# First unit's row maxima beside the projection's last pairs; last unit's denominators inverted bank by bank

### What is the reference?

```python
x = x + layernorm(attn(layernorm(x), Wq, Wk, Wv, Wo))   # x: 2 x 1024 x 1024
x = x + layernorm(ffn(layernorm(x), ...))               # inner width 2752
# attn: 32 query heads, 8 key heads, 32 wide
q = q * cos + rotate_half(q) * sin; k = k * cos + rotate_half(k) * sin
scores = einsum('bhgtd,bhkd->bhgtk', qg, k) / sqrt(32)  # causal mask
ctx = einsum('bhgtk,bhkd->bhgtd', softmax(scores), v)
out = ctx @ Wo.T
```

### What was edited?

The units are taken in the order of the batch elements (8 of the first, then 8 of the second). Units 0 and 1 are loaded at pair 10 of the projection, into the memory that held raw weights. The 36 blocks of unit 0's maxima are multiplied and reduced within pairs 15 to 19 (8, 8, 8, 8 and 4), in banks of PSUM that are free there; its maxima are put in order, transposed, copied and stored, and 12 blocks of unit 1 follow behind pair 19. The constants of later stages are computed in front of pair 19's blocks. The wait for the last stores moves into the attention stage, in front of the load of unit 2. For the last unit, VectorE inverts the denominators of each of the four banks straight from PSUM, multiplies, and takes the low half; ScalarE takes the high half. The tail's wait for its constants moves from the start of TensorE's stream to its first transpose. GpSimd's sum of the rotation becomes a difference and a sum of half the size, with a table fewer.

```diff
-FFN_AT, LOAD_Z_AT = (13, 15, 16), (12, 13, 15)
+FFN_AT, LOAD_Z_AT = (4, 9, 14), (3, 8, 13)
...
+UNITS, BB, QB = 2 * KVH, 36, 6
+HB = QB // 2
+NQ = BB // QB
+NQUADS = UNITS * NQ
+MAX_LEAD = NQ + 2
+
+EARLY_BLOCKS, BESIDE_BLOCKS = MAX_LEAD * QB, BB
+
+STORED = 7
+RING, ST_RING, M_RING = 2 * QB, 3, 3
...
+def place_of(u):
+
+    return u // KVH, u % KVH
+
+
+def load_unit(sp, K, u):
+
+    b, r = place_of(u)
+    for row, hl in ((0, 0), (DH, 1), (2 * DH, 0)):
+        src = K.q_dram[hl, r * P:(r + 1) * P, b * T:(b + 1) * T].rearrange("(h d) n -> d h n", h=GQ)
+        sp.dma_start(K.qst[u % 3][row:row + DH, :, :], src).then_inc(K.ld_in[u % 3], 16)
+    for row, hl in ((0, 0), (DH, 0), (2 * DH, 1)):
+        sp.dma_start(K.kst[u % 3][row:row + DH, :], K.k_dram[hl, r * DH:(r + 1) * DH, b * T:(b + 1) * T])\
+            .then_inc(K.ld_in[u % 3], 16)
+
+
+def store_rows(sp, K, u):
+
+    for hl in range(2):
+        sp.dma_start(K.qst[u % 3][96 + hl:97 + hl, :, :], K.mrow[hl * 32:(hl + 1) * 32, :]).then_inc(K.rows_in, 16)
+
+
+def multiply_for_max(nc, pe, K, bank, G):
+
+    u, s = divmod(G, BB)
+    l, kt = tile_of(s), key_tile(s)
+    if s == 0:
+        pe.wait_ge(K.ld_in[u % 3], (u // 3 + 1) * 96)
+    wait(pe, K.m_red, G - M_RING + 1)
+    diagonal = s == base(l)
+    if diagonal:
+        nc.tensor.matmul(bank, K.identb[:], K.maskb[:], start=True, stop=False, skip_group_check=True)
+    for h in range(GQ):
+        last = nc.tensor.matmul(bank[:, h * P:(h + 1) * P], K.qst[u % 3][0:96, h, l * P:(l + 1) * P],
+                                K.kst[u % 3][0:96, kt * P:(kt + 1) * P],
+                                start=not diagonal, stop=True, skip_group_check=True)
+    last.then_inc(K.m_mm, 1)
+
+
+def greatest_of_block(nc, dve, K, bank, G):
+
+    u, s = divmod(G, BB)
+    l = tile_of(s)
+    dve.wait_ge(K.m_mm, G + 1)
+    if s == 0:
+        wait(dve, K.m_all, u)
+    nc.vector.tensor_reduce(K.mpart[:, :, l, s - base(l)], bank.rearrange("p (h c) -> p h c", h=GQ), AX.X, ALU.max)\
+        .then_inc(K.m_red, 1)
...
+def greatest_of_unit(nc, dve, K, u):
+
+    dve.wait_ge(K.m_red, (u + 1) * BB)
+    nc.vector.tensor_reduce(K.negm[:], K.mpart[:].rearrange("p h t k -> p (h t) k"), AX.X, ALU.max, negate=True)\
+        .then_inc(K.m_all, 1)
+    dve.wait_ge(K.m_all, u + 1)
+    wait(dve, K.rows_t, u)
+    nc.vector.tensor_scalar(K.maug[:, 0, :], K.negm[:], 1.0 / MS, None, ALU.mult).then_inc(K.maug_hi, 1)
+    dve.wait_ge(K.maug_hi, u + 1)
+    nc.vector.scalar_tensor_tensor(K.maug[:, 1, :], K.negm[:], 1.0 / MS, K.maug[:, 0, :], ALU.mult, ALU.subtract)\
+        .then_inc(K.maug_ok, 1)
+
+
+def turn_rows(nc, K, bank):
+
+    nc.tensor.transpose(bank.bitcast(F16)[0:2 * GQ * UT, 0:P], K.maug[:].rearrange("p x n -> p (x n)"), K.ident[:])\
+        .then_inc(K.rows_t, 1)
+
+
+def copy_rows(nc, K, bank):
+
+    nc.scalar.activation(K.mrow[:], bank.bitcast(F16)[0:2 * GQ * UT, 0:P], ACT.Copy).then_inc(K.rows_out, 1)
...
+        wraw = K.early[:, 0:2 * NC * GW].rearrange("p (i n) -> p i n", i=2)
+        xin = K.early[:, 2 * NC * GW:].rearrange("p (i n) -> p i n", i=3)
+        spare = K.wos[:].rearrange("p c n -> p (c n)").bitcast(F32)
+        tab = spare[:, 0:2 * T].rearrange("p (x n) -> p x n", x=2)
+        ra, rb = (spare[:, 2 * T + i * 4 * TB:2 * T + (i + 1) * 4 * TB].rearrange("p (k x n) -> p k x n", k=2, x=2)
+                  for i in range(2))
+        rhl = spare[:, 2 * T + 8 * TB:2 * T + 12 * TB].bitcast(F16).rearrange("p (k h x n) -> p k h x n", k=2, h=2, x=2)
...
+        MB = [XP[:, 4 * i:4 * i + 4, :].rearrange("p c q -> p (c q)") for i in range(2)] + [VP[1][:]]
...
+        LAST_PAIR = NTB * NPAIR - 1
+
+        def beside(k):
+
+            n = BESIDE_BLOCKS // NPAIR + 1
+            first = (k - (LAST_PAIR + 1 - NPAIR)) * n
+            return range(first, min(first + n, BESIDE_BLOCKS)) if first >= 0 else range(0)
...
+                if k == 10:
+                    for i in range(2):
+                        sp.wait_ge(r_out[i], 64 * ((STORED + 1 - i) // 2))
+                    sp.wait_ge(w_max, N_GROUPS + N_WO)
+                    sp.wait_ge(lo_pool, N_GROUPS - 1)
+                    load_unit(sp, K, 0)
+                    load_unit(sp, K, 1)
+                if k == LAST_PAIR:
+                    sp.wait_ge(K.rows_out, 1)
+                    store_rows(sp, K, 0)
                 store(k, t, j)
                 if k in LOAD_Z_AT:
                     m = LOAD_Z_AT.index(k)
                     load_z(2 * m)
                     load_z(2 * m + 1)
-            for i in range(2):
-                sp.wait_ge(r_out[i], 64 * NTB * NPAIR // 2)
...
+            pool.wait_ge(const_ok, 9)
+            nc.gpsimd.memset(K.kst01[96:98, :, :], MS).then_inc(const_ok, 1)
+            pool.wait_ge(const_ok, 10)
+            nc.gpsimd.memset(K.mpart[:], MASKED).then_inc(const_ok, 1)
...
-                nc.gpsimd.tensor_tensor(ra[:, k % 2, :, :], ra[:, k % 2, :, :], rb[:, k % 2, :, :], ALU.add)\
-                    .then_inc(r_add, 1)
+                for half, op in ((0, ALU.subtract), (1, ALU.add)):
+                    nc.gpsimd.tensor_tensor(ra[:, k % 2, half, :], ra[:, k % 2, half, :], rb[:, k % 2, 1 - half, :], op)\
+                        .then_inc(r_add, 1)
...
+            def constants():
+                scales(SO, SD + 1, N_GROUPS)
...
+                if k == LAST_PAIR:
+                    constants()
+                if k == LAST_PAIR + 1 - NPAIR:
+                    dve.wait_ge(const_ok, 11)
+                for G in beside(k):
+                    greatest_of_block(nc, dve, K, MB[G % M_RING], G)
+                if k == LAST_PAIR:
+                    greatest_of_unit(nc, dve, K, 0)
                 rotate(k, t)
...
+            for G in range(BESIDE_BLOCKS, EARLY_BLOCKS):
+                greatest_of_block(nc, dve, K, MB[G % M_RING], G)
...
+                if k == LAST_PAIR:
+                    act.wait_ge(K.rows_t, 1)
+                    copy_rows(nc, K, VP[0][:])
                 rotated_high(k)
...
+                blocks = list(beside(k))
+                if k == LAST_PAIR + 1 - NPAIR:
+                    pe.wait_ge(v_out, NT)
                 for half in range(2):
                     for c in range(NC):
+                        if (half * NC + c) % 2 == 1 and blocks:
+                            multiply_for_max(nc, pe, K, MB[blocks[0] % M_RING], blocks.pop(0))
                         for a, b in ((0, 0), (0, 1), (1, 0)):
                             last = nc.tensor.matmul(PR[k % 2][half][:], whl[j + 1][:, a, c, half * P:(half + 1) * P],
                                                     K.xT[:, b, c, t * TB:(t + 1) * TB],
...
+            pe.wait_ge(K.maug_ok, 1)
+            pe.wait_ge(sc_ok, N_GROUPS + 1)
+            turn_rows(nc, K, VP[0][:])
+            for G in range(BESIDE_BLOCKS, EARLY_BLOCKS):
+                multiply_for_max(nc, pe, K, MB[G % M_RING], G)
...
         def context_of(u, half):
-            return K.ctxT[:, :, u % 2, half, u // 2, :]
+            b, r = place_of(u)
+            return K.ctxT[:, :, b, half, r, :]
...
-            load(0)
-            load(1)
+            for i in range(2):
+                sp.wait_ge(K.r_out[i], 64 * NTB * NPAIR // 2)
             load(2)
-            rows(0)
             sp.dma_start(K.wo_raw, wo.rearrange("p (c n) -> p c n", c=NC)).then_inc(wo_in, 16)
-            for u in range(UNITS + 1):
+            for u in range(UNITS):
...
-                if first:
+                if first and bank - 2 < FINAL * 4:
                     wait(pe, den_ok, bank - 1)
-                kt = u % 2 * UT + key_tile(s)
-                v = K.vals[:, kt, u // 2 * DH:(u // 2 + 1) * DH]
+                elif first:
+                    pe.wait_ge(l_cu, bank - 1 - FINAL * 4)
+                b, r = place_of(u)
+                kt = b * UT + key_tile(s)
+                v = K.vals[:, kt, r * DH:(r + 1) * DH]
...
-            for g in range(FIRST, LAST):
...
+            for g in range(LAST):
...
+            def last_high(a):
+                act.wait_ge(l_cu, a + 1)
+                nc.scalar.activation(context_of(FINAL, 0)[:, 2 * a:2 * a + 2, :],
+                                     by_tile(cu[:, FINAL % 2, :])[:, 2 * a:2 * a + 2, :], ACT.Copy).then_inc(l_hi, 1)
...
+            def last_context(a):
+                bank = FINAL * 4 + a
+                dve.wait_ge(av_done, FINAL * BB + base(2 * a + 2))
+                dve.wait_ge(m_all, UNITS)
+                wait(dve, l_cu, a)
+                inverse = mpart[:].rearrange("p h t k -> p (h t k)")
+                nc.vector.reciprocal(inverse, AV[bank % 2][:, 1, :, :].rearrange("p t n -> p (t n)")).then_inc(l_inv, 1)
+                dve.wait_ge(l_inv, a + 1)
+                here = cu[:, FINAL % 2, a * 2 * P:(a + 1) * 2 * P]
+                nc.vector.tensor_tensor(here, AV[bank % 2][:, 0, :, :].rearrange("p t n -> p (t n)"), inverse, ALU.mult)\
+                    .then_inc(l_cu, 1)
```

(137 more changed lines are left out.)

81 lines of the change are left out of this document (16 added, 65 removed).

### What did one profiled run look like?

How to read it: one execution, slowest core, us unless ns; L and a number is a source line. 1 busy time by engine, 2 the same in 40 slices (tenths; PEclk the granted TensorE clock), 3 DMA queues, 4 the chain that set the end, 5 groups by cost and what they waited for, 6 DMA issues and landing times.

```text
span 2427.7 us, 48126 instructions
## 1 busy us (share of the span) xinstructions
PE 2304.6 (95%) x20347; PEld 1275.3 (53%) x20437; DVE 1348.5 (56%) x2069; ACT 856.9 (35%) x1380; POOL 641.8 (26%) x472
## 2 busy tenths in 40 slices
PE   6899959999999996989899999999999999999998
PEld 4445537777777773545344444444444544444443
DVE  6544366676776650777866666666666678100000
ACT  3211106777777773243333333333333222100000
POOL 2523311222222222243243243233233200100000
PEclk9999969999999998999999999999999999999999
DMA  4322132112112102223323323323322476714110
GB/s 173 130 91 63 52 79 89 43 40 54 45 38 55 46 21 63 87 82 104 84 56 84 79 60 80 79 62 77 79 66 61 113 193 148 245 35 128 35 35 35
DMA packets 118390, 193.58 MB, mean 80 GB/s; under 512 B 16352, under 2 KB 83680, under 8 KB 115264
## 3 DMA queue, kind: packets, MB, share of 16 engines
q1 hardware_dynamic: 118176, 190.50, 27.6%
HBM read 139.86 MB, written 50.07 MB: 78 GB/s over the span
## 4 chain that ended last, share of the span: by engine, by line
PE 46%; DVE 2%; SPq 2%; DMA 1%; issue 1%; ACT 0%; DVEq 0%; ACTq 0%
PE d_ps L1176 32%; PE d_ps L1202 14%; SPq L1070 1%; DVE wos L1526 1%; DVE region L1537 1%; DMA d_zn<-in_down_sz 1%; DMA held<-h_rows 0%; SPq L1054 0%; DVE wos L1516 0%; DVE wos L1514 0%; DVE wos L1531 0%; DVE d_o_st L1544 0%; SPq L1047 0%; DVE region L1708 0%; ACT region L1352 0%
## 5 line engine op out<-in xcount | busy, mean ns | idle before, releaser
L811 DVE TENSOR_REDUCE b_mpart<-b_m 128x4 f32<-128x512 f32 x576 | 357.3, 684 | 176.9 <-PE b_m L701 176.8
L1176 PE MATMUL d_ps<-region,d_wc 128*128 128x512 f16 (+1 forms) x1848 | 402.6, 380 | 8.0 <-ACT wos L1303 5.4
L1176 PE MATMUL d_ps<-region,held 128*128 128x512 f16 (+1 forms) x1848 | 400.7, 379 | 0.0
L757 ACT ACTIVATE region<-b_st,k_score 128x512 f32<-128x512 f32 x576 | 349.2, 696 | 89.9 <-PE b_st L688 89.1
L1176 PEld LDWEIGHTS d_ps<-region,d_wc 128*128 128x128 f16 (+1 forms) x1848 | 185.2, 100 | 223.1 <-issue 11.3
L1176 PEld LDWEIGHTS d_ps<-region,held 128*128 128x128 f16 (+1 forms) x1848 | 185.0, 100 | 213.8
L701 PE MATMUL b_m<-b_kst,b_qst 96*128 96x128 f16 x2304 | 230.4, 225 | 30.9 <-DMA b_kst<-k_rows 20.8
L719 PE MATMUL b_av<-region,held 128*32 128x128 f32 x4608 | 233.7, 275 | 0.0
L719 PE MATMUL b_av<-region,b_ones 128*32 128x128 f32 x4608 | 231.4, 273 | 0.0
L688 PE MATMUL b_st<-b_qst,b_kst 98*128 98x512 f16 x576 | 219.7, 386 | 5.6 <-ACT region L757 5.4
L701 PEld LDWEIGHTS b_m<-b_kst,b_qst 96*128 96x128 f16 x2304 | 174.1, 100 | 86.2 <-DVE b_mpart L811 17.9
(11 more groups left out here) (195 smaller groups left out, 2734.5 us busy)
## 6 DMA issues: line engine op xcount, KB each, us to landing
b_qst<-q_rows SPq DMA_DIRECT2D x48, 256.0 KB, 4.2
wos<-in_gu_sz SPq DMA_DIRECT2D x40, 256.0 KB, 6.7
h_rows<-d_xin SPq DMA_DIRECT2D x40, 256.0 KB, 2.6
h_rows<-d_x SPq DMA_DIRECT2D x40, 256.0 KB, 3.0
d_zn<-in_gu_sz SPq DMA_DIRECT2D x36, 256.0 KB, 6.8
a_xin<-in_x SPq DMA_DIRECT2D x16, 512.0 KB, 5.6
q_rows<-a_rhl SPq DMA_DIRECT2D x64, 128.0 KB
region<-den_rows SPq DMA_DIRECT2D x64, 128.0 KB, 2.7
```

The source lines that it names most:

```text
L757: nc.scalar.activation(p32[:, G % RING, :], ST[G % ST_RING][:], ACT.Exp, scale=K.k_score[:, u // 4:u // 4 + 1]).then_inc(exp_done, 1)
L811: nc.vector.tensor_reduce(mpart[:, :, l, s - base(l)], M[G % M_RING][:].rearrange("p (h c) -> p h c", h=GQ), AX.X, ALU.max).then_inc(m_red, 1)
L1176: last = nc.tensor.matmul(bank(e, j)[0:w, :], wc[c % 2][:, j, a, k, 0:w], K.X[:, 4 * b:4 * b + 4, FACTOR[j], x, k, :], start=(j in OPENS a ...
```

### How fast was the old version?

| | |
|---|---|
| the profiled execution's own time | 2429.82 us |
| its span | 2427.7 us |
| TensorE products busy | 2304.6 us (95%) |
| VectorE busy | 1348.5 us (56%) |
| last product of the projection, then the wait for the reloaded heads | ends 313.46 us, 20.8 us |
| VectorE's constants of later stages | 315.77 to 321.60 us |
| VectorE's reduction of one block, mean of 576 | 684 ns |
| reciprocals on VectorE: of 1 element a partition, of 32 | 0.16 us, 0.35 us |
| granted clock 345 to 370 us; 940 to 945, 950 to 960 us | 0.50; 0.62, 0.58 |

### Faster or slower?

Run time went down by 1.7%.

The changed kernel takes 2386.6 us (median of 4 runs, 2384.85 to 2391.16) against 2429.47 us (4 runs, 2427.7 to 2432.52): a ratio of 0.9825, 95% interval 0.9808 to 0.9842, so faster, by 42.9 us. The two profiled executions have spans of 2427.7 and 2384.7 us, so the traces hold the same 43 us.

| | before | after | earlier by |
|---|---|---|---|
| first product of pair 15 | 260.97 | 259.79 | 1.2 |
| last product of the projection ends | 313.46 | 323.78 | -10.3 |
| first score product | 365.94 | 336.53 | 29.4 |
| last weighted values (tail's first product less the wait) | 937.82 | 908.96 | 28.9 |
| first product of the tail | 954.77 | 912.47 | 42.3 |

The account below looks back on a forecast made before the run. TensorE was taken to set the time nearly everywhere, except at the attention stage's two seams; gains there of 27.5 and 12 us gave 2428.8 - 39.5 = 2389 us, range 2381 to 2399.

Parts of the forecast that it names:

- the stall: In the projection's last pair: VectorE's constants (5.8 us) ahead of its four maxima stall TensorE about 3 us, with three banks.
- the second seam: Between the last weighted values and the output projection: TensorE's wait falls from 17.0 to about 5 us, 12 us gained.
- 36 blocks beside the projection: Row-maxima blocks moved into the projection's last five pairs: with eight mask products, 44 x 0.22 = 9.7 us of longer projection.
- The wait of 20.8 us for the reloaded heads: After the projection, before the change: TensorE waits 20.8 us for stored heads to land and be read back.
- About 12 us from the projection's end to the first score: Left behind the projection: two rotations (2.4 us) and 12 blocks (7.5 us), or the last rotation's way and stores, and a barrier.
- two rotations: Work remaining behind the projection ahead of the first score product, put at 2.4 us.
- I give nothing for the clock: At either gap of the attention stage the clock falls, before and after, so no gain was counted for it.
- Between the seams nothing changes: Between the attention stage's two gaps the work is the same, so both gains (39.5 us) should reach the end.
- the tail starts from the barrier: After the attention stage: the tail starts from the barrier, so both gains should reach the end, 2389 us.
- the first seam: From projection's end to first score product: 52.5 us before, against 9.7 + 3 + 12 = 25 after, 27.5 us gained.

### Why was the prediction right where it was, and where it was off?

The prediction was 2389 us, from 39.5 us of gain; measured were 2386.6 us and 42.9 us. Its main mechanisms held. Two of its terms were taken too large, the stall (by 1.6 us) and the second seam (by 1.4 us); two were taken too small, by 1.2 us together, and it was luck that 1.2 us of gain from a place that it didn't name made up for them. The main cause of the outcome is that TensorE's standing time at both ends of the attention stage is gone: the first score product starts 29.4 us earlier (336.5 us instead of 365.9), and the wait between the last weighted values and the output projection is 3.5 us instead of 17.0. Undone one seam at a time, they come back: with the last unit's denominators sent through DRAM again the wait was 16.25 us (2403.0 us in all); with all of the first 48 blocks of maxima and the heads' loads put back behind the projection the first score came at 365.6 us (2415.5 us in all).

- *"36 blocks beside the projection lengthen it by 9.7 us."* Held. From the first product of pair 15 to the projection's end TensorE took 64.0 us instead of 52.5: 11.5 us more, of which 1.43 are a stall and the rest are 44 short steps of 0.22 to 0.23 us. In exchange VectorE's 0.60 us for each of these blocks no longer stands behind the projection: with the 36 blocks put back there and the heads still loaded early, the projection ended 11.2 us earlier and the first score came 9.8 us later. The Trainium skill's page "TensorE: Matmul & The Clock Gate", section "Wait — 56ns, not 53.3ns?", has products of 512 columns 426.7 ns apart at the low level of the clock and 215.7 ns at the high one. This case's trace agrees: products of the attention stage follow at 0.43 us at a granted clock of 0.50 (1.2 GHz) and at 0.22 us at 1.00 (2.4 GHz).
- *"The wait of 20.8 us for the reloaded heads falls away."* Held. They are loaded during pair 10, and neighbouring pairs start 11.2 to 11.4 us apart as against 11.25. With all blocks of maxima behind the projection and the load moved back there too, TensorE waited 20.74 us, and the first score came 19.2 us later than with the blocks alone moved.
- *"A stall of about 3 us in pair 19, since the constants (5.8 us on VectorE) stand ahead of its maxima."* This is the term that was mis-sized. The mechanism was right, since with the constants moved behind the maxima the stall was gone; but it was 1.43 us. I had taken 5.8 us for a property of the constants. It was their neighbourhood. In the kernel before, one of them lasted 2.34 us beside a sum on GpSimd of 2.34 us, and another 1.97 us until a GpSimd difference of 2.15 us ended. In the changed kernel GpSimd's sum is in two halves, two constants lasted 1.27 and 1.19 us, and all took 3.97 us; out of GpSimd's way they took 1.85 us.
- *"About 12 us from the projection's end to the first score."* Nearly held: 12.8 us. It was left open which of two chains ends last. By the trace it is the last rotation (2.36 us for its two products on VectorE, which the prediction called two rotations) over GpSimd (2.48 and 2.12 us), ScalarE (1.06 us) and the issue of four stores (2.54 us); the 12 blocks that remain were done 1.2 us before it. A memset of 0.95 us at the start of the next stage, for which the first score waits, was not in the sum.
- *Not foreseen:* pair 15 starts 1.2 us earlier. In the kernel before, pair 4 took 12.5 us with a granted clock of 0.50 from 99 to 105 us, and in the changed one 10.5 us at 1.00, as in all four kernels of the experiments; why the clock differs there is open. Later waits for ScalarE's copies of the values, two of them longer by 0.4 us and one of 0.56 us new, give part of that back.
- *"The second seam falls from 17.0 to about 5 us."* The right mechanism, a size too large. The reciprocal of 256 elements took 1.76 us (estimated 1.7), the product, the copy and the difference 0.42, 0.42 and 0.43 us (taken as 0.4), and so the chain of four instructions 3.0 us, as expected, but the switch of stages took 0.3 us where I had allowed 2. The gap is 3.5 us and the gain 13.4 instead of 12.
- *"I give nothing for the clock."* Held in its effect. The clock falls around both seams in both kernels: at the first, the granted clock was 0.50 from 318 to 336 us and again from 344 to 371 us before, and from 330 to 342 us after; at the second it was 0.50 and 0.61 in the tail's first two stretches of 2 us before, 0.61 and 0.54 after, and 1.00 in the next in both. But in the second gap itself it had been taken to fall after the change too, and there it stayed at 1.00 (0.60 before): it fell only once products ran again.
- *"Between the seams nothing changes, and the tail starts from the barrier."* Held: 572.4 us instead of 571.9 from first score to last weighted values, and 1472.2 instead of 1472.9 from the tail's first product to the end. The new order of the heads costs nothing that shows; it was never run by itself.

With these sizes the terms close. The predicted gain at the first seam was 52.5 - 9.7 - 3 - 12 = 27.8 us before rounding; 27.8 + 1.6 (stall) + 1.2 (pair 15) - 0.8 (projection's end to first score) - 0.4 (blocks) = 29.4 us, the measured value. The second seam gave 13.4: 12.7 from the denominators' way and 0.7 from the tail's constants, for which TensorE no longer waits.

### What carries over to other kernels?

Where a stage opens with one engine pacing another (here 48 blocks at VectorE's 0.60 us, of which TensorE needs 0.22), put that work between the dense products of the stage before: it then costs little more than what the dense engine needs (here 10.1 us, and 1.4 of stall, against 21.0 behind it). Order the work so that the first unit's inputs are written to DRAM long before they are read; that was worth twice as much as the overlap itself. Do the last unit's closing arithmetic bank by bank on the engine beside PSUM even if each instruction is dearer there (a reciprocal of 1.76 us instead of 0.35), since only the last bank's share stands on the path; the whole unit's way through DRAM and GpSimd cost 12.7 us more.

### What did the runs show of the hardware?

VectorE's small instructions can last as long as a large one on GpSimd. With 4 elements a partition, one took 0.17 us alone and 2.34 us beside a GpSimd sum of 2.34 us that had started 0.02 us before it; in the changed kernel one took 1.27 us beside the first half of a sum that ran from 312.96 us. With the constants moved behind the maxima they were quick, but another small instruction, 0.18 us alone, then lasted 1.22 us, until a GpSimd difference ended at 318.99 us. The Trainium skill's page "SBUF — State Buffer", section "SBUF: two separate sides", says that the port pair which VectorE and GpSimd share is an exclusive lock held for the whole instruction, and that on VectorE's side instructions with two inputs in SBUF, or in a mode that uses both port pairs, take it. These lengths agree with the lock, and so does the drop of the constants from 3.97 to 1.85 us once they stood where GpSimd was idle; no row shows the mode of an instruction. The rows, first of the kernel before, then of the changed one (GpSimd's two halves stand in one row):

```profile
315.93 2.34 POOL L229 TENSOR_TENSOR a_ra<-a_ra,a_rb 128x1024 f32<-128x1024 f32 x1 [5.14 <-DVE a_rb L312]
315.95 2.34 DVE L291 TENSOR_SCALAR a_ebits<-a_ebits 128x4 int32<-128x4 int32 x1
```

```profile
312.96 2.49 POOL L370 TENSOR_TENSOR wos<-wos 128x512 f32<-128x512 f32 x2 [6.72 <-DVE wos L453]
312.99 1.27 DVE L432 TENSOR_SCALAR a_ebits<-a_ebits 128x4 int32<-128x4 int32 x1
314.29 1.19 DVE L433 TENSOR_SCALAR sc<-a_ebits 128x4 int32<-128x4 int32 x1
```

Not all of VectorE's instructions suffer: the reductions from PSUM kept their pace of two in 1.28 us while GpSimd's sum of the next pair ran at 326.25 us.

The tail's length from its first product to the end varies from 1471.3 to 1479.8 us between the six profiled executions, with no change to its code. In the two longest (1476.2 us with the last unit through DRAM, 1479.8 with the loads late), TensorE waited longest where it enters the last weights of the feed-forward part, and its clock fell there. Waits of TensorE in the kernel with the loads late (us in all, times, longest), and its stretches of 10 us from there (busy TensorE with its instructions, then granted clock, DMA share, GB/s):

```profile
PE d_ps L1307 <- DVE region L1642: 5.2, 2, 4.7
```

```profile
1971.00:1981.00 10.00, 5.31 (x25) 0.98 1.05 200
1981.00:1991.00 10.00, 9.47 (x38) 0.85 1.02 187
1991.00:2001.00 10.00, 10.00 (x48) 1.00 1.03 208
```

In the changed kernel the two waits there came to 2.8 us, the longer 2.1, and the clock stayed at 1.00. With the last unit through DRAM they came to 4.5, the longer 4.0, and the clock was 0.91 and 0.92 over 20 us. With all blocks behind the projection one wait of 2.1 us went with a clock of 0.83 over 10 us, and in the kernel before waits of 2.5 and 1.5 us left it at 1.00: the length of the wait alone doesn't decide. Nor does a fall of the clock alone make a long tail, since that of the kernel with all blocks behind is the shortest. The longer waits and the slower products account for about 4 of the 7.6 us by which the longest tail exceeds the changed kernel's (an estimate: waits of 5.2 us instead of 2.8, and 24 products in 7.02 us instead of 5.36); the rest is open. The DMA share is 1.01 or more around these waits in every run, so such transfers may be what moves the end from run to run; no run here isolated it. It is one reason to read a change of this size from the milestones of the traces and not from the total alone.
